# Six first tiles at once, 512-wide tiles in the second layer, centred linear weights and a reordered output norm in a two-layer attention kernel

## The edit

- Loads of layer 0: two for x and two each for the left and right weights (chunk 0, then chunks 1 and 2), where there were three of each. All six first `m` tiles are begun with feature chunk 0, left and right, and finished tile by tile with chunks 1 and 2.
- Layer 1 projects over 512 tokens, as layer 0 does (`project_half` is gone); the scores of a whole group follow its six tiles.
- The linear weights and the bias of layer 1 are centred over the outputs, so the context has mean zero, and its norm needs only the sum of squares (ScalarE, `Square` with a sum) in place of VectorE's statistics. VectorE adds the bias for batches 8 to 13; a matmul adds it for 14 and 15 alone (before for 8 to 15).
- The output norm: mean from the sum that the residual addition accumulates, squares on ScalarE, variance, power and shift on GpSimd for spans 4 to 6; for the last two batches the roots of both norms are made on ScalarE (`Sqrt`, with a table loaded ahead).
- Warm-up: 17 matmuls on the values 1.6666 and -0.6667 in place of 15 on zeros.
- New orders on all engines; in `context` the product with the low part of `hlin` comes last.

```diff
-WARM_UP = 15
+WARM_UP = 17
+WARM_VALUES = (1.6666, -0.6667)
...
+PE_BIAS = 14
+
+ACT_ROOTS = 7
...
+FIRST_WEIGHTS = [(0, LEFT), (0, RIGHT), (1, LEFT), (2, LEFT), (1, RIGHT), (2, RIGHT)]
...
-            for c in range(HC):
-                sp.dma_start(raw_w[0][LEFT][:, c], w_feat[0, LEFT, :, c]).then_inc(w0_landed[LEFT][c], DMA)
-                sp.dma_start(x_in[0][:, c], x_feat[0, :, c]).then_inc(x0_landed[c], DMA)
-            for c in range(HC):
-                sp.dma_start(raw_w[0][RIGHT][:, c], w_feat[0, RIGHT, :, c]).then_inc(w0_landed[RIGHT][c], DMA)
+
+            sp.dma_start(raw_w[0][LEFT][:, 0], w_feat[0, LEFT, :, 0]).then_inc(w0_landed[LEFT][0], DMA)
+            sp.dma_start(x_in[0][:, 0], x_feat[0, :, 0]).then_inc(x0_landed[0], DMA)
+            sp.dma_start(raw_w[0][RIGHT][:, 0], w_feat[0, RIGHT, :, 0]).then_inc(w0_landed[RIGHT][0], DMA)
+            sp.dma_start(x_in[0][:, 1:HC], x_feat[0, :, 1:HC]).then_inc(x0_landed[1], DMA)
+            for k in (LEFT, RIGHT):
+                sp.dma_start(raw_w[0][k][:, 1:HC], w_feat[0, k, :, 1:HC]).then_inc(w0_landed[k][1], DMA)
             sp.dma_start(raw_w[0][LIN], w_feat[0, LIN]).then_inc(lin0_landed, DMA)
...
+            def first_part(side, oc, hc, part, half=None):
+
+                columns = slice(0, TOK) if half is None else slice(half * TOK // 2, (half + 1) * TOK // 2)
+                w = w_lo if part == 2 else w_hi
+                x = ht_lo[0] if part == 1 else ht_hi[0]
+                return nc.tensor.matmul(place(("m", 0, side * HC + oc))[:, columns], w[:, 0, side, hc, chunk(oc)],
+                                        x[:, hc, columns], start=hc == 0 and part == 0 and half != 1,
+                                        stop=hc == HC - 1 and part == 2)
+
             def project_first():
 
+
+                pe.wait_ge(w0_hi_done, FIRST_WEIGHTS.index((0, LEFT)) + 1)
+                for half in range(2):
+                    pe.wait_ge(x0_hi_done, half + 1)
+                    for oc in range(HC):
+                        first_part(LEFT, oc, 0, 0, half)
+                pe.wait_ge(w0_lo_done, FIRST_WEIGHTS.index((0, LEFT)) + 1)
+                for oc in range(HC):
+                    first_part(LEFT, oc, 0, 2)
+                pe.wait_ge(x0_lo_done, 1)
+                for oc in range(HC):
+                    first_part(LEFT, oc, 0, 1)
+                pe.wait_ge(w0_hi_done, FIRST_WEIGHTS.index((0, RIGHT)) + 1)
+                for part in (0, 1):
+                    for oc in range(HC):
+                        first_part(RIGHT, oc, 0, part)
+                pe.wait_ge(w0_lo_done, FIRST_WEIGHTS.index((0, RIGHT)) + 1)
+                for oc in range(HC):
+                    first_part(RIGHT, oc, 0, 2)
+
+                for side in (LEFT, RIGHT):
+                    for oc in range(HC):
+                        for hc in range(1, HC):
+                            if oc == 0:
+                                pe.wait_ge(w0_hi_done, FIRST_WEIGHTS.index((hc, side)) + 1)
+                                pe.wait_ge(x0_hi_done, hc + 2)
+                            first_part(side, oc, hc, 0)
+                            if oc == 0:
+                                pe.wait_ge(x0_lo_done, hc + 1)
+                            first_part(side, oc, hc, 1)
+                        for hc in range(1, HC):
+                            if oc == 0:
+                                pe.wait_ge(w0_lo_done, FIRST_WEIGHTS.index((hc, side)) + 1)
+                            last = first_part(side, oc, hc, 2)
+                        last.then_inc(tile_full, 1)
+
+            def project(n, t):
...
+                pe.wait_ge(att_hi_done, span_of(k) + 1)
+                pe.wait_ge(hlin_hi_done, k + 1)
+                nc.tensor.matmul(dst, att_hi[:, b], hlin_hi[:, b, :], start=True, stop=False)
+                pe.wait_ge(att_lo_done, span_of(k) + 1)
+                nc.tensor.matmul(dst, att_lo[:, b], hlin_hi[:, b, :], start=False, stop=False)
+                if k < PE_BIAS:
                     pe.wait_ge(hlin_lo_done, k + 1)
                 else:
                     drained_after(pe, ("lin", k))
-                if k == 0:
-                    pe.wait_ge(constants_set, 6)
-                if C_BANKS <= k < LAYER1 + C_BANKS:
-                    pe.wait_ge(normalised, k - C_BANKS + 1)
-                elif k >= LAYER1 + C_BANKS:
-                    pe.wait_ge(centred_done, k - LAYER1 - C_BANKS + 1)
-                dst, b = c_bank[k % C_BANKS][:, 0:H + ONES], place_in_group(k)
-                nc.tensor.matmul(dst, att_hi[:, b], hlin_hi[:, b, :], start=True, stop=False)
-                nc.tensor.matmul(dst, att_hi[:, b], hlin_lo[:, b, :], start=False, stop=False)
-                if late:
-                    pe.wait_ge(att_lo_done, span_of(k) + 1)
-                nc.tensor.matmul(dst, att_lo[:, b], hlin_hi[:, b, :], start=False, stop=True)\
+                nc.tensor.matmul(dst, att_hi[:, b], hlin_lo[:, b, :], start=False, stop=True)\
...
             scores(9)
-
-            project_half(3, 0)
-            transpose(1, 1)
-            project_half(3, 1)
-            transpose(1, 2)
+            scores(10)
+            scores(11)
+            linear(10)
+            linear(11)
             context(8)
             context(9)
-            project_half(3, 2)
-            linear(10)
-            linear(11)
-            scores(10, 3)
-            scores(11)
-
-            project_half(4, 0)
-            project_half(4, 1)
+            project(3, 0)
+            project(3, 1)
+            project(3, 2)
             context(10)
             context(11)
-            project_half(4, 2)
+            project(3, 3)
+            project(3, 4)
+            project(3, 5)
             linear(12)
+            scores(12)
+            scores(13)
             linear(13)
-            scores(12, 4)
-            scores(13)
-
-            project_half(5, 0)
-            project_half(5, 1)
+            scores(14)
+            scores(15)
             context(12)
             context(13)
-            project_half(5, 2)
             linear(14)
-            scores(14, 5)
-            scores(15)
             linear(15)
             context(14)
             context(15)
...
+            def squares(k):
+
+                act.wait_ge(c_full, k + 1)
+                nc.scalar.activation(z[group(k)][:, place_in_group(k)], c_bank[k % C_BANKS][:, 0:H], ACT.Square,
+                                     accum_out=square_sum[:, k:k + 1]).then_inc(squares_done, 1)
+
+            def root_table():
+
+                act.wait_ge(constants_set, 7)
+                nc.scalar.activation(root[:, 0:1], out_eps[:], ACT.Sqrt)
+
+            def ln_root(s):
+                k0, k1 = SPANS[s]
+                act.wait_ge(squares_done, k1 - LAYER1)
+                nc.scalar.activation(root[:, k0:k1], square_sum[:, k0:k1], ACT.Sqrt).then_inc(act_root_done, 1)
+
+            def out_squares(k):
+                g, b = group(k), place_in_group(k)
+                act.wait_ge(mean_done, span_of(k) - FIRST_OUT_SPAN + 1)
+                nc.scalar.activation(z[g][:, b], residual[g][:, b], ACT.Square, bias=minus_mean[:, k:k + 1],
+                                     accum_out=out_square_sum[:, k:k + 1]).then_inc(out_squares_done, 1)
+
+            def out_root(s):
+                k0, k1 = SPANS[s]
+                if s < len(SPANS) - 1:
+                    act.wait_ge(out_squares_done, k1 - LAYER1)
+                    nc.scalar.activation(out_var[:, k0:k1], out_square_sum[:, k0:k1], ACT.Sqrt,
+                                         bias=out_eps[:], scale=1.0 / H).then_inc(act_out_root_done, 1)
+                else:
+                    act.wait_ge(out_moments_done, 1)
+                    nc.scalar.activation(out_var[:, k0:k1], out_moments[:, 1:2], ACT.Sqrt,
+                                         bias=out_eps[:]).then_inc(act_out_root_done, 1)
...
+            def linear_means():
+                dve.wait_ge(w1_landed[LIN], DMA)
+                nc.vector.reduce_sum(lin_sum[:], raw_w[1][LIN], axis=AXIS.X).then_inc(lin_sum_done, 1)
+
+            def linear_means_scaled():
+                dve.wait_ge(lin_sum_done, 1)
+                nc.vector.tensor_scalar(lin_shift[:], lin_sum[:], -1.0 / H, None, ALU.mult)\
+                  .then_inc(lin_shift_done, 1)
...
+            def second_linear_low(c):
+                dve.wait_ge(lin1_hi_done, c + 1)
+                nc.vector.scalar_tensor_tensor(out=w_lo[:, 1, LIN, c], in0=raw_w[1][LIN][:, c],
+                                               scalar=lin_shift[:, c:c + 1],
+                                               in1=w_hi[:, 1, LIN, c].bitcast(F32),
+                                               op0=ALU.add, op1=ALU.subtract).then_inc(lin1_lo_done, 1)
...
+                nc.vector.tensor_tensor(z[group(k)][:, place_in_group(k)], c_bank[k % C_BANKS][:, 0:H], gain[:],
+                                        ALU.mult).then_inc(gained_done, 1)
...
```

(142 more changed lines are left out.)

538 lines of the change are left out of this document (295 added, 243 removed), and 5 rows, old and new, of the table TILES.

## The program it belongs to

```python
h = hidden_state                                   # x, 64 x 128 x 384
for l in range(2):
    m_left = einsum('bsh,oh->bso', h, W_left[l]); m_right = einsum('bsh,oh->bso', h, W_right[l])
    u_left = einsum('bih,bjh->bij', h, m_left) / temper
    u_right = einsum('bih,bjh->bij', h, m_right) / temper
    u = u_left * adj_tri + u_left * diag_mask + u_right * swapaxes(adj_tri, 1, 2)
    e = exp(u) * adj
    attention = e / (sum(e, axis=2, keepdims=True) + 1e-10)
    h_lin = einsum('bsh,oh->bso', h, W_lin[l]) + b_lin[l]
    ctx = matmul(attention, h_lin)
    h = relu((ctx - mean(ctx)) / (std(ctx, ddof=1) + 0.001) * ln_a[l] + ln_b[l])
out = layernorm(x + h)                             # eps 1e-5
```

## Where the time went without the edit

| what | value |
|---|---|
| time, median of 3 (lowest to highest) | 139.31 us (139.1 to 139.39) |
| span of the profiled execution | 137.2 us |
| TensorE matmul busy | 122.8 us, 707 matmuls |
| VectorE / ScalarE / GpSimd busy | 91.4 / 56.0 / 10.7 us |
| chain that ended last, by engine | PE 82%, DVE 4%, DMA 4%, issue 3% |
| span and mean granted clock, cores 0, 1, 6, 7 | 136.8 to 137.2 us at 0.81 |
| span and mean granted clock, cores 2 to 5 | 124.3 to 125.6 us at 0.97 |
| granted clock of core 0 by stretch | 1.00 to 12 us, 0.86 in 12:16, 0.81 from 16 to 128 us |
| idle of TensorE before its instructions, by releaser | 1.6 us issue, 1.4 us VectorE (first x chunks), 1.2 us start, 0.3 us transposes |
| GpSimd power of two rows (the norms' roots) | 9 instructions, mean 705 ns |

### One profiled run, no edit

One profiled execution on the slowest core, in us unless ns is written; L12 is line 12 of the kernel. 1 busy time (PEld: TensorE's weight loads), 2 busy tenths in 40 slices (PEclk: granted clock), 3 DMA queues, 4 the chain that ended last, 5 costly groups with the idle time before them and its releaser, 6 DMA issues.

```text
span 137.2 us, 1891 instructions; the slowest of 8 cores (124.3 to 137.2 us)
## 1 busy us (share of the span) xinstructions
PE 122.8 (90%) x707; PEld 116.3 (85%) x707; DVE 91.4 (67%) x233; ACT 56.0 (41%) x100; POOL 10.7 (8%) x25
## 2 busy tenths in 40 slices
PE   6879999999999999999999999999999999995100
PEld 6648889998888899999999899999999999994000
DVE  0467496395775665685585265995577577988991
ACT  3135944334317338655062757310413131162070
POOL 2000000000020200000022000200010202101331
PEclk9999888888888888888888888888888888888555
DMA  4999999710000000029300000000000000002035
GB/s 127 202 277 307 346 350 253 194 33 0 0 2 0 0 5 0 2 86 262 116 0 0 0 0 5 0 0 0 0 0 5 0 2 0 0 0 115 0 141 203
DMA packets 4184, 10.40 MB, mean 76 GB/s; under 512 B 592, under 2 KB 2128, under 8 KB 4176
## 3 DMA queue, kind: packets, MB, share of 16 engines
q1 hardware_dynamic: 4176, 10.29, 24.9%
HBM read 8.72 MB, written 1.57 MB: 75 GB/s over the span
## 4 chain that ended last, share of the span: by engine, by line
PE 82%; DVE 4%; DMA 4%; issue 3%; ACT 1%; POOL 1%; SPq 1%; POOLq 0%
PE tile L318 17%; PE tile L317 17%; PE tile L316 17%; PE u_bank L317 4%; PE u_bank L318 4%; PE u_bank L316 4%; DMA x_in<-x_feat_dram 4%; PE tile L338 3%; PE tile L436 2%; PE c_bank L421 2%; PE c_bank L425 2%; PE c_bank L422 2%; PE c_bank L318 2%; PE c_bank L317 2%; PE c_bank L316 2%
## 5 line engine op out<-in xcount | busy, mean ns | idle before, releaser
L316 PE MATMUL tile<-ht_hi,w_hi 128*128 128x256 f32 (+1 forms) x90 | 29.8, 331 | 0.0
L318 PE MATMUL tile<-ht_hi,w_lo 128*128 128x256 f32 (+1 forms) x90 | 29.7, 330 | 0.0
L317 PE MATMUL tile<-ht_lo,w_hi 128*128 128x256 f32 (+1 forms) x90 | 29.7, 330 | 0.0
L318 PEld LDWEIGHTS tile<-ht_hi,w_lo 128*128 128x128 f32 x90 | 19.8, 220 | 0.8
L316 PEld LDWEIGHTS tile<-ht_hi,w_hi 128*128 128x128 f32 x90 | 19.8, 220 | 0.6
L317 PEld LDWEIGHTS tile<-ht_lo,w_hi 128*128 128x128 f32 x90 | 19.8, 220 | 0.6
L316 PE MATMUL tile<-w_hi,ht_hi 128*128 128x384 f32 x48 | 17.9, 372 | 0.0
L318 PE MATMUL tile<-w_hi,ht_lo 128*128 128x384 f32 x48 | 17.7, 368 | 0.0
L317 PE MATMUL tile<-w_lo,ht_hi 128*128 128x384 f32 x48 | 17.7, 368 | 0.0
L1085 POOL TENSOR_TENSOR root<-moments,half 128x2 f32<-128x2 f32 (+1 forms) x9 | 6.3, 705 | 109.8 <-DVE moments L824 109.8
L316 PE MATMUL u_bank<-m_hi,ht_hi 128*128 128x256 f32 x48 | 14.8, 308 | 0.0
(11 more groups left out here) (86 smaller groups left out, 222.4 us busy)
## 6 DMA issues: line engine op xcount, KB each, us to landing
residual<-x_tok_dram SPq DMA_DIRECT2D x2, 768.0 KB, 6.3
z<-w_feat_dram SPq DMA_DIRECT2D x6, 192.0 KB, 6.3
residual<-w_feat_dram SPq DMA_DIRECT2D x2, 576.0 KB, 14.8
out_dram<-residual SPq DMA_DIRECT2D x3, 384.0 KB, 2.5
adj<-adj_pair_dram SPq DMA_DIRECT2D x2, 512.0 KB, 11.2
x_in<-x_feat_dram SPq DMA_DIRECT2D x3, 256.0 KB, 6.0
x_in<-x_feat_dram SPq DMA_DIRECT2D x1, 768.0 KB, 11.6
hlin<-w_feat_dram SPq DMA_DIRECT2D x1, 576.0 KB, 8.3
```

The source lines that it names most:

```text
L316: nc.tensor.matmul(dst, lhs_hi, rhs_hi, start=first, stop=False)
L317: nc.tensor.matmul(dst, lhs_hi, rhs_lo, start=False, stop=False)
L318: return nc.tensor.matmul(dst, lhs_lo, rhs_hi, start=False, stop=last)
```

## Forecast, written ahead of the run

TensorE was taken as the bound, almost without pause from 8.57 to about 127 us at clock 0.81. Savings 1.0 + 1.2 + 1.1 + 2.0 = 5.3 us, less 0.6, gave 139.3 - 4.7 = 134.6 us; 8 in 10 between 132.2 and 137.6.

## Timing with the edit

Run time went down by 10.3%.

Measured side by side on one chip, the kernel before took 139.3 us (median of 8 executions, 138.84 to 139.39) and the changed kernel 135.36 us (median of 8, 124.27 to 136.86). The two can't be compared by these medians alone: five executions of the changed kernel had two to four cores at a granted clock of 0.81 for most or all of the span (135.19 to 136.86 us), three had all cores at 0.955 or more (124.27, 124.5 and 125.74 us), and all eight of the kernel before took the time that goes with 0.81 (the profiled one had four cores there). Which chip this was is not on record. The ratio of the result, 0.897 (95% interval 0.888 to 0.906), sets those three against the eight of the kernel before.

What follows compares the result with a forecast made beforehand.

Steps and rivals of the forecast that it cites:

- the sentence that set the high clock aside: Whole kernel: if the clock stayed higher on all cores, the time would be near 127 us; little sign seen, no chance given.
- Start: First matmuls: 18 instead of 9 on chunk 0 of x fill TensorE's 0.99 us wait for the second chunk; 1.0 us saved.
- Columns: Middle of the kernel: six of eight bias matmuls go, 6 x 0.20 us; 1.2 us saved.
- wait before the last context: End: TensorE's 1.56 us wait shrinks, with softmaxes two linear tiles earlier and low part of hlin last; 1.1 us saved.
- width saves "almost nothing": Layer 1 projection: matmul cost goes by columns, so 512-wide tiles by themselves save almost nothing.
- Tail: From 126.46 us to the last vector instruction, 7.9 us with three GpSimd powers: squares and roots on ScalarE save about 2 us.
- Allowance of 0.6 us: Layer 1: 0.6 us taken off the gain for new waits where whole groups of scores follow six tiles.
- middle: Stretch between start and tail: bias matmuls removed, 1.2 us, and less waiting before the last context, 1.1 us.
- The rival that was feared: Warm-up values lower the clock earlier (0.8 us), layer 1's coarser order opens gaps of 0.5 us or more: 140.5 us; slower 0.09.

## Afterwards

### Why the prediction was wrong

Forecast were 134.6 us: 139.3 us less 4.7 us, or 3.4%, with the clock left as it was. The measured ratio is 0.897, three times that gain. The time of all eight executions together, 135.36 us, lies near the forecast only because it mixes two clocks: five executions at 135.2 to 136.9 us and three at 124.3 to 125.7 us.

**The main cause of the measured outcome is the granted clock of TensorE; the change itself gave only 2.1 to 2.5%.** On the chip of the first measurement all eight executions of the kernel before took 139.3 us, the time it has where some cores are at 0.81; three of eight of the changed kernel kept every core at 0.955 or more and took 124.3 to 125.7 us. The ratio 0.897 sets those three against a kernel before at 0.81. On the three chips of the later runs the kernel before, unchanged, took 127.25 to 128.3 us in 36 of 39 executions and 139.6 to 141.2 us in the other three. So the clock alone moves the kernel before by 11.4 us (139.3 to 127.9 us), which is most of the 14.4 us between 139.3 us and 0.897 times that, 124.9 us. Like for like the change is worth 2.1% and 2.2% at the high clock (ratios 0.9791 and 0.9782; 127.85 us to 124.96 and 125.01 us, on two chips), and 2.5% at 0.81 (139.3 us to 135.77 us, the median of the five such executions, 3.5 us). Whether the change helped the first chip to keep the clock is not settled: 3 of 8 against 0 of 8 could be chance, and nothing in the other runs points to a cause in the kernel. On the later chips the same changed kernel had one execution in nine with lowered cores, the kernel before three in 39.

The step that failed is the sentence that set the high clock aside (the time "would be near 127 us; I see little sign of that"). The sign was in the table of before: four cores at 0.97 spanned 124.3 to 125.6 us beside four at 0.81 with 136.8 to 137.2 us. A clock that differs between cores of one execution of one program is not decided by the program alone, and can be another in the next execution. The range had to hold both or say which it meant. The figure was off as well: the changed kernel with all cores at the high clock took 124.3 to 125.9 us in eleven executions, and near 127 to 128 us is the kernel before.

The terms of the sum, by the two cores at 0.81 that were profiled (core 0 before, core 3 after), whose spans differ by 3.6 us (137.2 to 133.6 us). No run put the first loads, the tile order or the output norm back alone, so these are readings of stretches, not measurements of single edits:

- *Start, 1.0 us forecast from filling a wait of 0.99 us with more work on the first feature chunk: nothing, even -0.7 us there.* The first linear tile, after all six projected tiles, starts at 19.93 us before and at 20.66 us after:

```profile
10.79 0.86 PE L338 MATMUL tile<-ht_hi,w_hi 128*128 128x512 f32 x3
...
19.93 0.37 PE L316 MATMUL tile<-w_hi,ht_hi 128*128 128x384 f32 x1
```
```profile
11.09 0.55 PE L355 MATMUL tile<-ht_hi,w_hi 128*128 128x512 f32 x1 [1.29 <-ACT w_hi L564]
...
20.66 0.37 PE L342 MATMUL tile<-w_hi,ht_hi 128*128 128x384 f32 x1
```

  The wait was filled, and a wait of 1.29 us for the next weights, whose two chunks come as one piece, took its place. In both kernels 36 of the 54 full-width matmuls are left at the first of these lines, and neither TensorE waits from there to the linear tiles: that point did not move forward but came 0.3 us later. The 36 then took 9.6 us where they had taken 9.1 us, because the clock had already fallen. Stretches of 4 us, core 0 before and core 3 after (us, busy TensorE with its matmuls, in the first table further engines; the third number from the right is the granted clock):

```profile
8.00:12.00 4.00, 3.43 (x15) 2.71 (x16) 3.56 (x8) 1.62 (x4) 0.00 (x0) 1.00 1.01 322
12.00:16.00 4.00, 4.00 (x18) 3.30 (x16) 1.34 (x3) 2.93 (x5) 0.00 (x0) 0.86 0.98 307
```
```profile
8.00:12.00 4.00, 2.71 (x12) 0.88 1.01 302
12.00:16.00 4.00, 4.00 (x17) 0.81 1.01 382
```

  At the high clock there is no gain either: the linear tiles began at 18.4 to 20.5 us, 19.2 us in the mean, on twenty cores of the kernel before (sixteen of them with the changed warm-up), and at 18.8 to 20.7 us, 19.6 us in the mean, on twenty of the changed kernel.
- *Columns, 1.2 us forecast, wait before the last context, 1.1 us:* from the first linear tile to the end of the last matmul are 107.4 us before and 104.0 us after, 3.4 us less, where 2.3 us were forecast. The wait came out at 1.2 us (1.56 us became 0.20 us, with 0.19 us more at the third matmul). Six bias matmuls at 0.20 us are 1.2 us by the rows, not measured by themselves: with the six put back the kernel took 127.73 us for 125.0 us, but 1.7 us of that was a wait that the edit made. The claim that width saves "almost nothing" was too small: with the changed kernel's 512-wide tiles made in halves of 256 columns the same stretch takes 0.6 us more at the high clock. The transposes' wait of 0.3 us went as well.
- *Tail, 2.0 us forecast from squares and roots on ScalarE: 1.2 us by the forecast's own measure, 0.9 us of the span.* From the first matmul of the last context to the last vector instruction are 7.9 us before and 6.7 us after (123.62 to 130.34 us). From the end of the last matmul to the end of the span are 9.9 us before and 9.0 us after, as 0.4 us are lost again behind the last vector instruction. The last matmul before:

```profile
126.95 0.37 PE L425 MATMUL c_bank<-hlin_hi,att_lo 128*128 128x386 f32 x1
```

  Of the power operations of GpSimd the trace of the kernel before has four here, 0.54 to 0.86 us each, not three. The last root went from GpSimd to ScalarE, from 0.54 us to 0.30 us and a reciprocal of 0.16 us, but the chain still runs one batch after the other on VectorE: the addition of batch 14 at 126.28 us, the scale of batch 15 at 127.75 us, its addition at 128.41 us, statistics and two more steps, until 130.34 us. Eight full-width vector instructions of 0.55 to 0.62 us, 4.6 us together, make up most of the 6.2 us from the start of the last matmul to there, and they were not shortened.
- *Allowance of 0.6 us for new waits where scores follow six tiles: nothing there, and a larger one elsewhere.* On the core at 0.81 TensorE has no wait between 11.09 us and the last context. The new wait is in layer 0 and shows at the high clock. The new order put the split of the second x group ahead of four tile copies on ScalarE. By core, that split could begin between 17.9 and 22.6 us, when its load of 768 KB was in. With a late load ScalarE, VectorE and TensorE stop in turn (1.79 us at one bank). In three profiled executions of the changed kernel, on the twenty cores at the high clock, the split began at 21.4 us or later on seven cores, which took 122.1 to 123.1 us, and by 20.8 us on thirteen, which took 120.1 to 122.0 us. A core without the wait gained about 4 us (124.3 to 125.6 us before, 120.3 to 120.9 us after), the time of the slowest core 2.8 to 2.9 us. With the split put behind the copies, nothing else changed, three executions took 122.8 to 124.0 us, 3.8% under the kernel before instead of 2.2%.

The terms missed one by one and in both directions (start -0.7 us for 1.0 us, middle 3.4 us for 2.3 us, tail 0.9 us for 2.0 us, allowance 0 us for -0.6 us), so that 3.6 us for 4.7 us at the low clock is in part luck.

The rival that was feared was that the values of the warm-up bring the clock down some us earlier. Values do not decide whether cores are lowered, as far as these runs tell: with zeros the changed kernel had the same time on one chip and 0.8 us less on the other, and the kernel before with values stayed at a ratio of 0.9996 and 1.0006. But where cores were lowered, the clock did fall earlier: on four cores of the kernel before between 12 and 14 us, on four of the changed kernel in the stretches 4 to 6, 6 to 8 and, on two, 9 to 10 us. On the slowest core that is the 0.4 us by which the 36 matmuls took longer. Whether the values or the fuller start of TensorE brought it is open, for no execution with lowered cores was profiled with either taken out.

### What to carry to other kernels

Look at the spans and granted clocks of all cores before any sum: where they differ inside one execution, state the time for each clock and compare only executions of the same one; one set of executions on one chip turned a gain of 2.5% into 10% here. On an engine with a fixed order, a copy that waits for a late load belongs behind the work that frees banks, even if the load is usually in time, for the slowest core sets the time. More work on the first piece of a load gains nothing if the next piece, made larger, comes later by as much: look for the point after which the engine no longer waits, and whether it moves.

### What the runs showed of the hardware

- The low clock came to cores in pairs. In some executions one pair of a die was at 0.81 and the other at 0.97 under the same program (the kernel before, 139.62 us: cores 2 and 3 took 137.8 and 137.6 us, all others 124.8 to 125.8 us); in others both pairs of a die were lowered, to the same clock or not (the kernel before, 140.45 us: cores 4 and 5 at 0.84, cores 6 and 7 at 0.80). In the profiled execution of the kernel before the granted clock went from 1.00 to 0.81, between the two levels of 2.4 and 1.2 GHz, by about 13 us and stayed until TensorE was done; it went back to 1.00 between 45 and 50 us on one pair of the changed kernel, with TensorE busy before and after.
- The Trainium skill, page "TensorE: Matmul & The Clock Gate", section "Seeing it yourself" (in its Part 1), describes a peak-current limiter that "takes the whole die to K/N = 13/16" once a third core of the die runs dense matmuls. The level agrees with the 0.81 here. The rest agrees only in part, and the measurement decides: seven executions had all four cores of a die lowered, but in others two cores of a die were at 0.81 and two at 0.97, and in 36 of 39 executions of the kernel before on three chips, with all eight cores at work, no core was lowered. The page also says that operands of zeros don't trip it; no run here is on zeros throughout, and a warm-up on zeros changed nothing that shows.
- The load of the second x group, 768 KB on each core, was used at 18.7 us on one core and at 22.1 us on another in one execution of the changed kernel, each time as soon as it was in. The same program's cores differ by 3.4 us in when this load is in.
- The difference of clock is worth 9 to 10% of the time: the changed kernel's cores took 120 to 124 us at 0.96 to 0.98 and 132.4 to 134.7 us at 0.81, the kernel before 124 to 126.5 us and 136.8 to 139.4 us.
